# A key buffer for self attention, and key stacks loaded at another place in the program

## The chip, the cores and the metric

The kernel runs on the eight cores of one Trainium2 chip. Each core computes one of the eight batch elements, with the same program and without talking to the others. The time is that of the slowest core, in microseconds on the device. Each core has TensorE (matmuls), VectorE, ScalarE and GpSimd for the rest, and SyncE, which here only issues DMAs and waits for them.

## The reference

Four transformer-like layers are applied to x (256 tokens of 128 features per core), with a context of 1601 tokens. Layers 0 to 2 each have self attention, cross attention over the context, and a feed-forward part; layer 3 is attention over the context with a router over experts. What matters here is the cross attention of layers 0 to 2, with 16 heads of 8 features:

```python
q = (h @ w_q + b_q).reshape(B, L, H, D)
kv = (ctx @ w_kv + b_kv).reshape(B, Lc, 2, H, D)
scores = jnp.einsum('bqhd,bkhd->bhqk', q, k) / jnp.sqrt(D)
attn = softmax(scores)          # layer 2: over the 16 largest only
o = jnp.einsum('bhqk,bkhd->bqhd', attn, v)
```

In layer 1 the queries and keys of self and cross attention are also rotated by a table of cosines and sines.

## The kernel before

The program is a row of blocks with a barrier of all engines between them. For each of layers 0 to 2 there is `stage_between` (the output projection and feed-forward part of the layer before, the norm and the projections of the next one), `stage_attention(..., "self", vs)`, and for layers 0 and 1 `stage_attention(..., "cross")`; the cross attention of layer 2 and all of layer 3 are `stage_last`. Within a block each engine runs its own list of instructions, and semaphores join them. The self attention block ends with `Onward`: output projection, norm, and the projection of the cross queries, in six waves over two halves of the tokens, with some matmuls without a use (`keep_warm`) at its end, 14 of them, or 18 in layer 1.

Keys are held as key stacks. A float32 key is split into three bfloat16 parts, and for each of 8 head pairs the products of the parts take 48 rows (`STACK`), once in partitions 7 to 54 and once in 71 to 118. For the 1601 context keys these rows are built by way of DRAM: GpSimd splits a chunk of 400 or 401 keys (`split_k`, into `k3`, which the order listings call k_48 and k_66), SyncE stores the parts in `kc_dram` with three DMAs (`store_k`, line 170), four chunks per layer (`C_CHUNKS`), each after its semaphore `kp0` or `kp1`; `kst0` and `kst1` count what has landed. The keys of layer 0 are made in the self attention block of layer 0, those of layers 1 and 2 in the cross attention block of the layer before.

The loads from `kc_dram` into the SBUF tensor `k_flat` (`k_st` in the listings) stand in `Onward.sp` (line 867): 8 DMAs, for each 48 rows of two head pairs with all 1601 keys, so runs of 3202 bytes. They wait for the last score matmuls of the self attention (`x_done`), since the self attention keeps its own 256 keys in the same tensor, and, in layer 0, for the stores. SyncE then waits for their landing before the block's end:

```python
sp.wait_ge(s["loaded"].sem, s["loaded"].at(32 * NG))
```

What follows are the functions that the diff touches.

## Time and profile before

| | us |
|---|---|
| median of 3 runs | 851.35 (846.11 to 852.29) |
| span of the profiled execution, slowest core | 844.8 |
| spans of the eight cores | 835.0 to 844.8 |
| busy in the span: TensorE | 670.1 (79%) |
| VectorE | 521.4 (62%) |
| ScalarE | 492.5 (58%) |
| GpSimd | 95.1 (11%) |

The profiled execution has no time recorded beside its span; the median stands 6.55 us above that span. The span runs from the first to the last instruction of one core. On core 0 the self attention block of layer 0 ends, and its cross attention begins, at about 108 us; for layer 1 this is 306.5 us; `stage_last` begins at 499 us; `stage_between` from layer 0 to layer 1 runs from 226.5 to 253.7 us.

In the listings PE is TensorE, DVE VectorE, ACT ScalarE, POOL GpSimd, and SP SyncE; a q behind it means its queue of instructions. L999 is the end of an attention block, L664 that of `stage_between`.

### The profile page before, as it was taken

What the parts mean: (1) busy time and instruction counts of PE and PEld (TensorE: products, weight loads), DVE (VectorE), ACT (ScalarE), POOL (GpSimd) and SP (SyncE); (2) the same over time, 40 slices, a digit from 0 to 9 for tenths busy, and PEclk for the clock granted to TensorE, in tenths of its full rate; (3) what the DMA queues carried; (4) which work ended last, traced back from release to release, by engine and by line L of the source; (5) the groups of instructions that cost most, each with busy time, mean ns of one, the idle gap of its engine ahead of it and who ended that gap; (6) DMA issues with size and microseconds to landing.
All of it is one profiled execution on the core that took longest, in us unless ns stands there. A gap on an engine that the chain in (4) does not pass through costs nothing. (4 is left out here: it accounts for less than half of the span.)

```text
span 844.8 us, 15752 instructions; the slowest of 8 cores (835.0 to 844.8 us)
## 1 busy us (share of the span) xinstructions
PE 670.1 (79%) x6250; PEld 380.9 (45%) x6250; DVE 521.4 (62%) x990; ACT 492.5 (58%) x975; POOL 95.1 (11%) x219
## 2 busy tenths in 40 slices
PE   0689579999888879999898874486685677798995
PEld 0546234544464534544483531144443444554674
DVE  4364265777254447778234429999999988941213
ACT  0347137767644627777653745686668687565433
POOL 5005005400011112200001200000000000000000
PEclk9899979999988999999969996588787869799877
DMA  7132831300004361500000270000000000000000
GB/s 224 41 121 89 145 119 46 74 2 3 13 1 170 62 173 26 95 2 2 1 1 1 37 191 31 0 2 1 1 2 2 1 1 1 1 2 2 0 4 4
DMA packets 18075, 35.68 MB, mean 42 GB/s; under 512 B 2316, under 2 KB 13906, under 8 KB 16978
## 3 DMA queue, kind: packets, MB, share of 16 engines
q1 hardware_dynamic: 18002, 34.68, 15.6%
q8 instruction: 50, 0.82, 0.4%
q14 instruction: 23, 0.19, 0.1%
HBM read 26.34 MB, written 8.33 MB: 41 GB/s over the span
## 5 line engine op out<-in xcount | busy, mean ns | idle before, releaser
L1353 DVE TENSOR_REDUCE mpart<-ring 128x1 f32<-128x400 f32 (+2 forms) x352 | 167.9, 528 | 80.0 <-PE ring L1126 78.6
L1300 ACT ACTIVATE prob<-xa_ps 128x512 f32<-128x512 f32 (+1 forms) x256 | 149.2, 596 | 42.6 <-PE xa_ps L1195 35.9
L1126 PE MATMUL ring<-k_st,q_st 128*128 128x400 bf16 (+2 forms) x352 | 93.6, 332 | 15.5 <-ACT q_st L1279 10.3
L1195 PE MATMUL xa_ps<-q_st,k_st 128*128 128x256 bf16 (+1 forms) x512 | 98.6, 280 | 1.1 <-ACT prob L1300 0.7
L1971 ACT ACTIVATE prob<-xa_ps 128x512 f32<-128x512 f32 (+1 forms) x104 | 61.3, 606 | 40.6 <-PE xa_ps L1759 40.0
L1206 PE MATMUL xa_ps<-prob,va 128*9 128x128 f32 (+1 forms) x1664 | 81.6, 275 | 0.0
L1755 PE MATMUL xa_ps<-neg_id,un 128*128 128x128 bf16 (+1 forms) x416 | 46.8, 243 | 33.2 <-ACT prob L1971 32.2
L1887 ACT ACTIVATE un<-s_sb 128x1601 fp8e4<-128x1601 f32 x31 | 47.4, 1534 | 33.6 <-DVE s_sb L2247 33.6
L2238 DVE MAX8 mpart<-s_sb 128x8 f32<-128x1601 f32 x32 | 56.8, 1814 | 5.1 <-ACT s_sb L1897 5.1
L1897 ACT ACTIVATE s_sb<-ring 128x400 f32<-128x400 f32 (+1 forms) x128 | 58.7, 525 | 1.4 <-PE ring L1608 0.4
L2247 DVE MATCH_REPLACE8 s_sb<-m8b,s_sb 128x1601 f32<-128x1601 f32 x32 | 57.7, 1810 | 0.0
L2241 DVE MATCH_REPLACE8 s_sb<-mpart,s_sb 128x1601 f32<-128x1601 f32 x32 | 57.7, 1810 | 0.0
L2244 DVE MAX8 m8b<-s_sb 128x8 f32<-128x1601 f32 x32 | 56.9, 1814 | 0.0
L1755 PEld LDWEIGHTS xa_ps<-neg_id,un 128*128 128x128 fp8e4 (+1 forms) x416 | 30.0, 110 | 56.1 <-ACT prob L1971 38.1
L1195 PEld LDWEIGHTS xa_ps<-q_st,k_st 128*128 128x128 bf16 (+1 forms) x512 | 34.3, 99 | 45.7 <-issue 33.2
L1126 PEld LDWEIGHTS ring<-k_st,q_st 128*128 128x128 bf16 x352 | 34.1, 100 | 43.9 <-ACT q_st L1279 16.7
L1608 PE MATMUL ring<-k_st,q_st 128*128 128x400 bf16 (+1 forms) x128 | 42.2, 402 | 14.0 <-ACT s_sb L1897 10.3
L1206 PEld LDWEIGHTS xa_ps<-prob,va 128*9 128x9 f32 (+1 forms) x1664 | 26.4, 88 | 52.2 <-issue 29.4
L182 ACT ACT_TABLE_LOAD x22 | 28.2, 1283 | 35.6 <-PEq L999 20.3
L1759 PE MATMUL xa_ps<-q_st,k_st 128*128 128x256 bf16 (+1 forms) x208 | 45.9, 308 | 0.0
L1770 PE MATMUL xa_ps<-prob,va 128*9 128x128 f32 (+1 forms) x832 | 45.5, 302 | 0.0
L1279 ACT ACTIVATE q_st<-ring 64x512 bf16<-64x512 f32 x40 | 23.6, 591 | 33.0 <-PE ring L1149 25.1
(311 smaller groups left out, 1035.3 us busy)
## 6 DMA issues: line engine op xcount, KB each, us to landing
k_st<-kc_dram SPq DMA_DIRECT2D x24, 300.2 KB, 9.5
table<-in_rope SPq DMA_DIRECT2D x3, 1601.0 KB, 8.7
kc_dram<-k SPq DMA_DIRECT2D x9, 300.0 KB, 3.4
ctx_t<-in_ctxT SPq DMA_DIRECT2D x3, 800.5 KB, 5.3
w<-in_w SPq DMA_DIRECT2D x1, 2048.0 KB, 9.7
w<-in_w SPq DMA_DIRECT2D x1, 1856.0 KB, 8.1
kc_dram<-k SPq DMA_DIRECT2D x9, 200.0 KB, 4.5
w<-in_w SPq DMA_DIRECT2D x1, 1664.0 KB, 9.3
```

What stands on the lines that cost most here:

```text
L1126: nc.tensor.matmul(ring_ps[:, r % BANKS, 0:w], p.q_st[:, hf, 2 * t + pl, qt * P:(qt + 1) * P], k_st[:, t, pl, c0:c0 + w], start=True, stop ...
L1195: last = nc.tensor.matmul(out, k_st[:, t, pl, keys], p.q_st[:, :, 2 * t + pl, qt * P:(qt + 1) * P], start=True, stop=True)
L1206: last = nc.tensor.matmul(av_ps[32 * k:32 * k + VW, n % 4, :], va[0:sizes[j], 0, j, G * t + k, :], prob[0:sizes[j], s % NPROB, k * P:(k + ...
L1300: nc.scalar.activation(prob[0:size, s % NPROB, :], x_ps[0:size, s % XBANKS, :], ACT.Exp, scale=HEAD_SCALE).then_inc(g["exp"].sem, 1)
L1353: nc.vector.tensor_reduce(mpart[:, n % 4, row, c:c + 1], ring_ps[:, r % BANKS, 0:chunks[c][1]], AX.X, ALU.max).then_inc(g["red"].sem, 1)
L1755: nc.tensor.matmul(x_ps[0:sizes[j], s % XBANKS, k * P:(k + 1) * P], un[:, n % 2, k, keys], p.neg_id[:], start=k == 0, stop=False, skip_gro ...
L1897: nc.scalar.activation(s_sb[:, q % 4, c0:c0 + w], ring_ps[:, r % BANKS, 0:w], ACT.Copy).then_inc(g["rout"].sem, 1)
L1971: nc.scalar.activation(prob[0:size, s % NPROB, :], x_ps[0:size, s % XBANKS, :], ACT.Exp, scale=HEAD_SCALE).then_inc(g["exp"].sem, 1)
L2238: ins = nc.vector.max(best, sc)
L2241: ins = nc.vector.match_replace(sc, best, sc, -BIG)
L2244: ins = nc.vector.max(m8b[:, half, :], sc)
L2247: ins = nc.vector.match_replace(sc, m8b[:, half, :], sc, -BIG)
```

## The change

Self attention gets a tensor of its own for its 256 keys (`k_self`). The loads from `kc_dram` leave `Onward`. A new function `load_keys` loads one chunk of keys with two DMAs, one for each half of the partitions: 48 rows of all 8 head pairs, 400 or 401 keys each, so runs of 802 or 800 bytes. It is called in two places: for layers 1 and 2 four times at the start of `stage_between`, ahead of the rotation table; for layer 0 in the self attention block behind the store of each chunk, after a wait for that store's landing. SyncE no longer waits for the loads; TensorE does, at the start of the cross attention block and of `stage_last`.

```diff
+        self.k_self = self.sb("k_self", [P, 2 * NG, T], BF16)
...
+def load_keys(p, sp, layer, c):
+
+    c0, w = C_CHUNKS[c]
+    for hf in range(2):
+        rows = slice(HALF * hf + STACK_AT, HALF * hf + STACK_AT + STACK)
+        dst = p.k_flat[rows, :].rearrange("r (h c) -> r h c", h=NH // 2)[:, :, c0:c0 + w]
+        sp.dma_start(dst, p.kc_dram[layer % 2, :, hf, :, c0:c0 + w].rearrange("h r c -> r h c")).then_inc(p.sig("k_loaded").sem, 16)
...
     def sp(self, sp):
         p, s = self.p, self.s
+        if self.layer is not None:
+            for c in range(len(C_CHUNKS)):
+                load_keys(p, sp, self.nxt, c)
         if self.rope:
             sp.dma_start(self.table[:], p.io["rope"][:, :, 0:T]).then_inc(s["tab"].sem, 16)
...
-    def sp(self, sp, x_done, stores):
-        p, s = self.p, self.s
-        k_st = p.k_flat[:].rearrange("p (t h c) -> p t h c", t=NG, h=2)
-        sp.wait_ge(x_done.sem, x_done.at(2 * NU))
-        for st in stores:
-            sp.wait_ge(st.sem, st.at(96))
-        for t in range(NG):
-            for hf in range(2):
-                sp.dma_start(k_st[HALF * hf + STACK_AT:HALF * hf + STACK_AT + STACK, t], p.kc_dram[self.layer % 2, 2 * t:2 * t + 2, hf].rearrange("h r c -> r h c")).then_inc(s["loaded"].sem, 16)
-        sp.wait_ge(s["loaded"].sem, s["loaded"].at(32 * NG))
...
-            p.k_flat[:, 0:NKB * 2 * NG * T].rearrange("p (t h c) -> p t h c", t=NKB * NG, h=2)
+            p.k_self[:].rearrange("p (t h) c -> p t h c", h=2)
...
                 for b, c in kstore_at.get(k, []):
                     store_keys(b, c)
+                    if not cross:
+                        sp.wait_ge(g[f"kst{c % 2}"].sem, g[f"kst{c % 2}"].at(48 * (c // 2 + 1)))
+                        load_keys(p, sp, layer, c)
...
-            if onward:
-                onward.sp(sp, g["x"], [g["kst0"], g["kst1"]] if ahead else [])
...
             nc.tensor.matmul(av_ps[:].rearrange("p u c -> p (u c)"), p.zero[:, 0:P], p.zero[:], start=True, stop=True)
+            if cross:
+                pe.wait_ge(p.sig("k_loaded").sem, p.sig("k_loaded").at(128))
```

On SyncE, in the self attention block of layer 0, the last two chunks' stores, the loads and the start of the cross attention block stood like this (before):

```order
L170 DMA kc_dram<-k_48 128x3x400 [waits at_kp0]
L170 DMA kc_dram<-k_48 128x2x400
L170 DMA kc_dram<-k_48 128x400
L170 DMA kc_dram<-k_48 128x3x400 [waits at_kp1]
L170 DMA kc_dram<-k_48 128x2x400
L170 DMA kc_dram<-k_48 128x400
L867 DMA k_st<-kc_dram 48x2x1601 [waits at_kst1,at_kst0,at_x]
L867 DMA k_st<-kc_dram 48x2x1601 x7
L999 UNCONDITIONAL_BRANCH [waits at_wnext,on_loaded]
```

And now:

```order
L171 DMA kc_dram<-k_49 128x3x400 [waits at_kp0]
L171 DMA kc_dram<-k_49 128x2x400
L171 DMA kc_dram<-k_49 128x400
L180 DMA k_st<-kc_dram 48x8x400 [waits at_kst0]
L180 DMA k_st<-kc_dram 48x8x400
L171 DMA kc_dram<-k_49 128x3x400 [waits at_kp1]
L171 DMA kc_dram<-k_49 128x2x400
L171 DMA kc_dram<-k_49 128x400
L180 DMA k_st<-kc_dram 48x8x400 [waits at_kst1]
L180 DMA k_st<-kc_dram 48x8x400
L1001 UNCONDITIONAL_BRANCH [waits at_wnext]
```

Each chunk's two loads, with a wait for its stores ahead of them, now stand between its stores and the next chunk's; the block's end no longer waits for `loaded`.

On SyncE, from the end of the cross attention of layer 0 through `stage_between` to the start of the self attention of layer 1, before:

```order
L999 UNCONDITIONAL_BRANCH [waits at_kst1,at_kst0]
L668 UNCONDITIONAL_BRANCH [waits barrier_Pool_Activation_PE_DVE_SP_release]
L649 DMA bt_table<-in_rope 128x2x256
L664 UNCONDITIONAL_BRANCH [waits at_tab]
L1078 UNCONDITIONAL_BRANCH [waits barrier_Pool_Activation_PE_DVE_SP_release]
L1092 DMA w<-in_w 128x3712
```

And now:

```order
L1001 UNCONDITIONAL_BRANCH [waits at_kst1,at_kst0]
L681 UNCONDITIONAL_BRANCH [waits barrier_Pool_Activation_PE_DVE_SP_release]
L180 DMA k_st<-kc_dram 48x8x401 x2
L180 DMA k_st<-kc_dram 48x8x400 x6
L662 DMA bt_table<-in_rope 128x2x256
L677 UNCONDITIONAL_BRANCH [waits at_tab]
L1079 UNCONDITIONAL_BRANCH [waits barrier_Pool_Activation_PE_DVE_SP_release]
L1093 DMA w<-in_w 128x3712
```

The eight loads stand ahead of the rotation table, which VectorE and GpSimd read later in the same block.

## Rows read from the trace of the kernel before

**Rows 1.** Spans and mean granted clock of the cores: the slowest one.

```profile
core 0: 844.8 us, clock 0.880
```

**Rows 2.** TensorE's timeline, layer 0, end of self attention: start, length, [idle before <-releaser].

```profile
95.67 3.19 PE L176 MATMUL ring<-place,id_bf 128*128 128x512 bf16 x14
108.03 0.58 PE L1221 MATMUL xa_ps<-zero 1*128 1x512 bf16 x1 [9.17 <-PEq L999]
108.54 1.46 PE L1149 MATMUL ring<-q_parts,place 128*128 128x256 bf16 x6
```

**Rows 3.** SyncE's waits at the ends of self attention, layers 0 and 1: total, times, longest.

```profile
SPq L999 <- DMA k_st<-kc_dram: 13.8, 1, 13.8
...
SPq L999 <- DMA k_st<-kc_dram: 14.3, 1, 14.3
```

**Rows 4.** TensorE's timeline, layer 1, end of self attention.

```profile
302.19 4.05 PE L176 MATMUL ring<-place,id_bf 128*128 128x512 bf16 x18
306.54 0.37 PE L1221 MATMUL xa_ps<-zero 1*128 1x512 bf16 x1 [0.30 <-PEq L999]
```

**Rows 5.** SyncE's timeline, layer 1: the issues of the key loads.

```profile
286.76 3.65 SPq L867 DMA_DIRECT2D k_st<-kc_dram  x8
```

**Rows 6.** SyncE's timeline, layer 0: first and last chunk's stores, key loads.

```profile
65.84 1.45 SPq L170 DMA_DIRECT2D kc_dram<-k  x3
...
83.91 1.43 SPq L170 DMA_DIRECT2D kc_dram<-k  x3
90.04 3.66 SPq L867 DMA_DIRECT2D k_st<-kc_dram  x8
```

**Rows 7.** DMA issues at 226.5 and at 253.5 to 254.4: KB each, us to landing.

```profile
bt_table<-in_rope SPq DMA_DIRECT2D x1, 256.0 KB, 3.0
...
w<-in_w SPq DMA_DIRECT2D x1, 1856.0 KB, 8.1
vec<-in_v SPq DMA_DIRECT2D x1, 13.0 KB, 8.9
```

**Rows 8.** Busy time by stretches: last three columns PEclk, DMA share, GB/s.

```profile
67.00:68.00 1.00, 0.58 (x6) 0.29 (x3) 0.93 (x4) 1.00 (x3) 0.09 (x1) 1.00 0.98 308
69.00:70.00 1.00, 0.94 (x9) 0.49 (x6) 0.93 (x3) 0.96 (x4) 0.94 (x2) 1.00 0.08 16
...
90.00:92.00 2.00, 1.62 (x11) 0.90 (x9) 0.81 (x4) 0.59 (x3) 0.00 (x0) 1.00 0.44 115
92.00:94.00 2.00, 1.71 (x10) 0.91 (x8) 0.85 (x4) 0.68 (x2) 0.00 (x0) 1.00 1.13 183
...
102.00:104.00 2.00, 0.00 (x0) 0.00 (x0) 0.00 (x0) 0.00 (x0) 0.00 (x0) 0.50 1.07 160
106.00:108.00 2.00, 0.00 (x0) 0.00 (x1) 0.00 (x0) 0.01 (x1) 0.00 (x0) 0.50 0.05 6
...
482.00:484.00 2.00, 1.60 (x26) 1.30 (x26) 0.14 (x1) 1.32 (x2) 0.00 (x0) 1.00 0.90 200
502.00:504.00 2.00, 1.79 (x7) 0.50 (x6) 0.00 (x0) 1.71 (x5) 0.00 (x0) 1.00 1.01 396
```

**Rows 9.** DMA issues at 66.9 and at 90.5: KB each, us to landing.

```profile
kc_dram<-k SPq DMA_DIRECT2D x1, 100.2 KB, 3.8
...
k_st<-kc_dram SPq DMA_DIRECT2D x1, 300.2 KB, 5.5
```

**Rows 10.** Timelines of SyncE and VectorE, stage_between from layer 0 to 1.

```profile
226.45 0.66 SPq L649 DMA_DIRECT2D bt_table<-in_rope  x1
...
246.61 0.29 DVE L555 TENSOR_TENSOR bt_f<-bt_f,bt_table 128x128 f32<-128x128 f32 x1 [1.77 <-ACT bt_fk L543]
253.13 0.29 DVE L567 TENSOR_TENSOR k_parts<-bt_fk,k_parts 128x128 bf16<-128x128 f32 x1
```

**Rows 11.** VectorE's timeline, first reductions of cross attention, layers 0 and 1.

```profile
111.83 7.80 DVE L1353 TENSOR_REDUCE mpart<-ring 128x1 f32<-128x401 f32 x16 [16.88 <-PE ring L1126]
...
309.51 5.87 DVE L1353 TENSOR_REDUCE mpart<-ring 128x1 f32<-128x401 f32 x12 [8.45 <-PE ring L1126]
```

More of the change, by code:

```diff
@@ L710, in __init__ @@
         self.s.update(bias=p.sig("op_bo"), op=p.sig("op_mm"), res=p.sig("op_read"), x=p.sig("op_x"), proj=p.sig("pj_mm"), f=p.sig("pj_pf"),
-                      dchain=p.sig("pj_chain"), dparts=p.sig("pj_parts"), loaded=p.sig("on_loaded"))
+                      dchain=p.sig("pj_chain"), dparts=p.sig("pj_parts"))
         extra = 1 if self.biased else 0
@@ L714, in __init__ @@
         self.totals = dict(bmm=extra, bias=1, op=NC, res=NC, x=NC, mean=NC, xc=NC, sq=NC, var=NC, rv=2 * NC, rstd=NC, diag=NC, bc=NC, xn=NC, h=NC, proj=NC * self.per,
-                           f=NC * self.per, dchain=split, pchain=split, dparts=1, pparts=1, loaded=32 * NG)
+                           f=NC * self.per, dchain=split, pchain=split, dparts=1, pparts=1)
     def waves(self, first, upto):
@@ L999, in stage_attention @@
     with ExitStack() as ctx:
-        NKB = NQ
         k_st = p.k_flat[:, 0:2 * NG * S].rearrange("p (t h c) -> p t h c", t=NG, h=2) if cross else \
-            p.k_flat[:, 0:NKB * 2 * NG * T].rearrange("p (t h c) -> p t h c", t=NKB * NG, h=2)
+            p.k_self[:].rearrange("p (t h) c -> p t h c", h=2)
         va = p.va[:, layer % 2:layer % 2 + 1] if cross else vs
@@ L1391, in stage_attention @@
         totals.update(mx=NU)
+        p.sig("k_loaded").passed(128)
     if table is not None:
@@ L1589, in _ @@
             pe.wait_ge(g["zero"].sem, g["zero"].at(1))
+            pe.wait_ge(p.sig("k_loaded").sem, p.sig("k_loaded").at(128))
             nc.tensor.matmul(av_ps[:].rearrange("p u c -> p (u c)"), p.zero[:, 0:P], p.zero[:], start=True, stop=True)
```

## The prediction

> **What bounds the kernel now.** I read the spans of the cores first: core 0 is the slowest, 844.8 us [rows 1], and all working below is on its trace. The chain of waits is of no help here, since it only reaches back into the last stage; so I went to the two places where the change acts, the ends of the self attention stages and the feed-forward stages between layers, and looked at each engine's timeline there. What counts at each end is which engine arrives last at the barrier.
>
> Layer 0: TensorE is done with its last warming matmuls at 95.67 + 3.19 = 98.86 us, and then stands idle for 9.17 us before the cross attention stage begins at 108.03 [rows 2]. The queue's waits say why: SyncE sat 13.8 us on the landing of k_st<-kc_dram, the key stacks [rows 3]. Layer 1: TensorE ends at 302.19 + 4.05 = 306.24 and starts again at 306.54, after 0.30 us, though the same loads were issued there as well [rows 4]. Its onward work is simply longer than the load: eight issues from 286.76 on, 3.65 us [rows 5], then a wait of 14.3 us [rows 3], so landed at 304.7. Layer 2 shows the same picture as layer 1 (no gap). So of three loads only that of layer 0 costs anything: about 9 us at most are to be had, in one place.
>
> Why layer 0 is late: its keys are written by this same stage, the last chunk's stores are issued at 83.91, and the loads only at 90.04, when these have landed [rows 6].
>
> **The change, part by part.**
>
> *Own key buffer.* The copies that fill it are the same instructions into another tensor: 0 us. What it gives is that loads into k_st no longer wait for the self attention's matmuls.
>
> *Layer 0: loads by chunk.* SyncE now does, four times in a row: three stores, a wait for their landing, two loads. Two things follow. The next chunk's stores stand behind that wait and behind the two loads on SyncE, and their packets stand behind the loads' 600 KB in the DMA queue. That a queue is served in order is seen at 253.71: a transfer of 13 KB landed after 8.9 us because 1856 KB were ahead of it [rows 7]. The term needs the length of one such round:
>
> - from a load's issue to its first data: issue at 90.04 [rows 6], data from about 91.1; 1.1 us.
> - the load's data. 2.46 MB took from 91.1 to 106.0 with the engines full (share 1.13 and 1.07 at 183 and 160 GB/s, 0.05 after 106; a share of 0.44 from 90 to 92 puts the first data at 91.1 [rows 8]), 14.9 us, 3.7 us a chunk. But now a packet has 802 bytes and not 3202. The trace has such packets in the stores: 308 GB/s at a share of 0.98, against 396 GB/s at 1.01 for the 6404-byte packets of the last stage's inputs [rows 8]. Per packet and engine that is 41.6 against 32.4 ns for 802 bytes, 9.2 ns dearer. A load's 3202 bytes take 14.9 x 16 / 768 = 310 ns; four small packets add 3 x 9.2 = 28 ns, 9%. So 4.0 us a chunk, 16.2 us in all.
> - the stores' data, 600 KB at 308 GB/s: 1.9 us.
> - from their last data to the landing: first chunk, issued last at 66.9, landed 3.8 us later [rows 9], at 70.7, data over soon after 69.0 (share 0.08 from then on [rows 8]): 1.6 us. The last chunk took 90.04 - 83.91 = 6.1 us in all against 4.9 of the first [rows 6], so I take 2.0 us.
>
> One round is 1.1 + 4.0 + 1.9 + 2.0 = 9.0 us. In the kernel before, the first and the last of the four chunks are stored at 65.84 and 83.91 [rows 6], 6.0 us a chunk, so the rounds are longer than GpSimd's pace and the queue sets it. Chunk 0 lands at 70.7, and the others at 79.7, 88.7 and 97.7. GpSimd's split of the last chunk waits for chunk 1's landing (79.7); it is ready at 83.9 now and would be needed at 89.7: nothing. The last pair of loads is issued at 97.7 and lands 6.3 us later: before, the second DMA of the first pair, issued at 90.5, took 5.5 us [rows 9], which is 6.0 from the first issue, and 0.3 more for the small packets. That makes 104.0 us. SyncE itself is through at 98.6, just ahead of TensorE. The barrier then opens at about 99.2, TensorE comes to its new wait at once, and the first placing matmul starts at 104.0 and not at 108.54 [rows 2]: 4.5 us won, less 0.1 for the semaphore: **-4.4 us**. TensorE still idles 5 us ahead of it, so its slow start (clock at 0.50 in the idle stretch, [rows 8]) stays as it is.
>
> What the load rate is bound by decides this term. The rows show 160 to 183 GB/s for layer 0's loads to 48 partitions and 396 for loads to 128 [rows 8]. By the Trainium skill (SBUF — State Buffer, section Door 1: The DMA port swizzle) a transfer's bandwidth depends on how many of 16 ports its partitions reach, and 48 partitions of one half reach eight, which would be 217 GB/s, half of 435. By that an estimate for a chunk is 2.8 us and for a round 7.8, and the last load would land near 99.4, hardly later than TensorE. The trace shows less than this figure, so the sum goes by the rows.
>
> *Layer 1: loads in the feed-forward stage.* They stand ahead of the rotation table on SyncE's queue and in the DMA queue. Before, the table was issued at 226.45 [rows 10], landed after 3.0 us [rows 7], and VectorE first used it at 246.61 [rows 10], GpSimd a little earlier; some 17 us of slack. Now: 226.45 + 1.1 + 16.2 + 0.7 (256 KB) + 2.0 = 246.5. GpSimd splits one piece against VectorE's three and is long done; VectorE's chain is the one that ends the stage, at 253.13 + 0.29 = 253.42 [rows 10], so every microsecond after 246.61 is lost one to one. Nominally nothing is; but the landing is within 0.1 us of the need, and only the late side counts: **+0.4 us**, between 0 and 3.8 (35% slower packets). TensorE's wait in the cross stage passes at once, and the weights of the next layer, issued after the barrier, find the queue empty.
>
> *Layer 2: loads in the feed-forward stage.* No table there and no DMA in the self attention that follows; the wait of the last stage passes: 0 us. SyncE's removed waits at the ends of layers 1 and 2 give nothing either, as TensorE arrived last there.
>
> Sum: 844.8 - 4.4 + 0.4 = 840.8 us of span. The profile gives no time of its own beside the span; the median 851.35 is 6.55 above it. So **847.4 us**.
>
> **Rivals.**
>
> *All of layer 0's load is hidden.* The cover is 98.86 us; the last pair must land by 99.2, so a round may take 7.4 us and not 9.0. For it: the first pairs at the last load ran at 200 GB/s in layer 2 [rows 8]; packets of stores and loads might share the engines better than one after another. Against it: the rate on rows of layer 0, and the orderly landing of queued transfers [rows 7]. It gives: placing at 99.7 and not 108.54, 8.8 us; and TensorE is warm: VectorE's first reduction came 3.80 us after the stage's start in layer 0 and 2.97 in layer 1 [rows 4, 11], 0.8 more. 844.8 - 9.6 + 0.4 + 6.55 = 842.1. The Trainium skill (DMA: Bandwidth & Descriptors, Rules for kernel authors) says to issue a load early and to wait for it late, which is this case; here it holds only if nothing else stands in that queue.
>
> *The small packets are dear, and the table is late: slower.* One mechanism, the load's data time. If it grows by a factor f over the 14.9 us, layer 0 loses 14.8 (f - 1.09) of its 4.4 us, and VectorE in layer 1 waits 14.9 (f - 1.09) longer for the table. It decides from f = 1.24: 29.7 x 0.15 = 4.4. For it: loads are already far below the 396 GB/s, the cause isn't visible, and reads of 802 bytes at odd places may be worse than writes. Against it: 9% is what the stores' packets show. At f = 1.4: 847.0 + 29.7 x 0.31 = 856.2 us.
>
> *The change does nothing at layer 0:* the rounds drag to 10 us, so that the last load lands at 108 as before: 851.4. It lies inside the range.
>
> **How the numbers follow.** Forecast (partly hidden, 844 to 850) 0.56; all hidden 0.16; nothing at layer 0 0.13; slower 0.15, of which a third over 860. A measurement of this kernel tells about 1%, 8.5 us, from no change. All hidden is -1.09%, so most of its chance counts as faster: 0.15; slower by over 1% 0.05; within it 0.80. The range: the low end is the all hidden case, 841.8; the high end is f = 1.35 (layer 0 saves 0.5, table 3.8 late), 854.7.
>
> **What the profile after would show.** Stores of chunks 1 to 3 in layer 0 issued about 9 us apart, not 6.0; TensorE's first placing matmul in cross attention at 104, with a wait on k_st<-kc_dram of about 5 us; VectorE's rotation in the feed-forward stage of layer 1 at 246.6 plus the small shift; gaps of 0.3 us at the ends of layers 1 and 2. I am wrong if loads and stores overlap in the queue, or if an 802-byte load packet costs much more or less than a quarter of 310 ns plus 9.

## The result: 0.4% slower

The changed kernel takes 851.13 us (median of 20 runs, 849.39 to 854.75), the kernel before 848.51 us (20 runs). The ratio is 1.0037, 95% interval 1.0026 to 1.0049. I had predicted 847.4 us, 4.0 us below the 851.35 us that was known then. The measured time lies in my range (841.8 to 854.7), but the kernel became slower and not faster. The three runs known then had a median 2.8 us above that of the twenty, so the whole range stood that much too high. Timed once more beside the experiments below (e0) it lost twice as much: ratio 1.0074.

One run's time is that of its slowest core, and the cores of one run differ by some 10 us. Each run lists the spans of all eight; the mean over cores and runs differs between two kernels with a standard error of 0.2 to 0.6 us, so below I give this *mean span* against the kernel before, timed beside it on the same chip. For that second timing it is +5.0 us (847.8 against 842.8). The experiments ran on three chips: e1 to e5, e8, e10 and e11 on one, e0, e6, e7, e9 and e12 to e15 on a second, e16 and e17 on a third; for the first timing the chip is not on record.

### The profile after

SyncE's timeline in layer 0, core 0 (start, length, instruction), against [rows 6]: stores and loads now alternate.

```profile
65.54 1.44 SPq L171 DMA_DIRECT2D kc_dram<-k  x3
70.76 0.85 SPq L180 DMA_DIRECT2D k_st<-kc_dram  x2
71.66 1.58 SPq L171 DMA_DIRECT2D kc_dram<-k  x3
80.14 0.84 SPq L180 DMA_DIRECT2D k_st<-kc_dram  x2
81.02 1.57 SPq L171 DMA_DIRECT2D kc_dram<-k  x3
89.40 0.83 SPq L180 DMA_DIRECT2D k_st<-kc_dram  x2
90.28 1.59 SPq L171 DMA_DIRECT2D kc_dram<-k  x3
99.47 0.83 SPq L180 DMA_DIRECT2D k_st<-kc_dram  x2
```

Chunk 0 lands at 70.76, as predicted (70.7). The rounds are 9.38, 9.26 and 10.07 us and not 9.0, so the last pair is issued at 99.47. TensorE's timeline on the same core, against [rows 2]:

```profile
95.39 3.18 PE L186 MATMUL ring<-place,id_bf 128*128 128x512 bf16 x14
100.79 0.37 PE L1223 MATMUL xa_ps<-zero 1*128 1x512 bf16 x1 [2.22 <-PEq L1001]
107.16 1.46 PE L1151 MATMUL ring<-q_parts,place 128*128 128x256 bf16 x6 [5.99 <-DMA k_st<-kc_dram]
```

The one wait of 9.17 us has become two: 2.22 us for SyncE, which comes late to the barrier, and 5.99 us for the last load. The placing matmul starts at 107.16, not at 104.0. Core 6 shows what the others can look like: rounds of 11.76, 11.21 and 10.99 us (the loads are issued at 69.56, 81.32, 92.53 and 103.52).

```profile
103.52 0.84 SPq L180 DMA_DIRECT2D k_st<-kc_dram  x2
```

In the feed-forward stage of layer 1, core 0, against [rows 10]: SyncE's two lines, its wait, and VectorE's first use of the table.

```profile
224.76 6.03 SPq L180 DMA_DIRECT2D k_st<-kc_dram  x8
231.21 1.75 SPq L662 DMA_DIRECT2D bt_table<-in_rope  x1
```

```profile
SPq L677 <- DMA bt_table<-in_rope: 13.4, 1, 13.4
```

```profile
246.45 0.29 DVE L565 TENSOR_TENSOR bt_f<-bt_f,bt_table 128x128 f32<-128x128 f32 x1 [4.90 <-DMA bt_table<-in_rope]
```

The table is used 21.6 us after the stage's start, where I had it landing after 20.05. VectorE's idle time ahead of it is 4.90 us and was 1.77: it would have been there 18.5 us after the start. That need differs from core to core in the kernel before as well: core 7's stage starts at 223.2, and VectorE comes to the table 18.0 us later, where core 0 has 20.2.

```profile
241.26 0.29 DVE L555 TENSOR_TENSOR bt_f<-bt_f,bt_table 128x128 f32<-128x128 f32 x1 [1.77 <-ACT bt_fk L543]
```

The load's data explain the landing (last three columns: granted clock, DMA share, GB/s): 136 to 148 GB/s between 228 and 242 us, against 160 to 183 in [rows 8].

```profile
228.00:230.00 2.00, 1.74 (x9) 0.97 (x8) 1.29 (x7) 1.05 (x5) 0.00 (x0) 0.86 1.16 141
236.00:238.00 2.00, 1.84 (x15) 1.49 (x13) 1.44 (x5) 1.21 (x2) 0.00 (x0) 1.00 1.15 148
240.00:242.00 2.00, 1.65 (x8) 0.89 (x8) 1.18 (x5) 0.93 (x3) 0.00 (x0) 1.00 1.15 136
244.00:246.00 2.00, 2.00 (x13) 1.04 (x12) 0.00 (x0) 0.66 (x3) 0.00 (x0) 1.00 0.18 52
```

From the start of the loads' first packet to the end of their last, the data of this stage take 17.9 us in the mean of the eight cores (15.5 to 19.5), and 14.9 us with packets of 3202 bytes (e6 below): a factor 1.20, where I had 1.09. TensorE idles longer ahead of layer 1's self attention, and its clock comes back later: it is at 0.50, which is 1.2 of its 2.4 GHz, after an idle time of 5.12 us that was 1.80.

```profile
253.78 0.58 PE L1223 MATMUL xa_ps<-zero 1*128 1x512 bf16 x1 [5.12 <-PEq L677]
```

```profile
252.00:254.00 2.00, 0.23 (x1) 0.10 (x1) 1.32 (x5) 0.26 (x1) 0.00 (x0) 0.61 0.00 0
254.00:256.00 2.00, 2.00 (x8) 0.66 (x7) 0.00 (x0) 1.22 (x2) 0.00 (x0) 0.50 0.50 104
256.00:258.00 2.00, 2.00 (x10) 1.23 (x10) 0.69 (x1) 0.07 (x1) 0.00 (x0) 0.50 0.83 334
258.00:260.00 2.00, 2.00 (x12) 0.83 (x11) 0.24 (x1) 1.11 (x2) 0.00 (x0) 0.68 0.93 383
```

Stage lengths as means over the eight cores of a profile, from the first instruction of one stage to that of the next: *L0* is self attention and cross attention of layer 0, *B+S* the feed-forward stage of layer 1 and the self attention behind it. All other stages are as before within 1 us.

| profile | L0, us | B+S, us |
|---|---|---|
| before | 181.6 | 80.3 |
| after, first timing | 182.5 | 83.4 |
| after, second timing | 183.9 | 84.3 |

Each length is that of one profiled execution, and profiles of kernels with the same code in these stages scatter: L0 from 182.5 to 186.0 us in the six with these rounds at layer 0, B+S from 78.5 to 81.7 us in the eleven with the table in time and 20 warming matmuls. So the mean spans carry the argument, and the lengths show in which stage a difference sits.

### The profile page after: what moved, and what is told of

Read it like the earlier page. It is cut to its first block and busy times, and to the rows that moved or that the text cites. A ratio compares the mean times of both kernels' runs of the same rounds, so it can differ in the third digit from the quotient of the medians.

```text
span 848.8 us, 15749 instructions; the slowest of 8 cores (838.0 to 848.8 us)
## 1 busy us (share of the span) xinstructions
PE 670.8 (79%) x6250; PEld 381.5 (45%) x6250; DVE 521.4 (61%) x990; ACT 492.3 (58%) x975; POOL 95.3 (11%) x219
## 5 line engine op out<-in xcount | busy, mean ns | idle before, releaser
L1357 DVE TENSOR_REDUCE mpart<-ring 128x1 f32<-128x400 f32 (+2 forms) x352 | 167.7, 527 | 83.0 <-PE ring L1128 81.5
L1208 PE MATMUL xa_ps<-prob,va 128*9 128x128 f32 (+1 forms) x1664 | 81.7, 275 | 0.0
L1197 PE MATMUL xa_ps<-q_st,k_st 128*128 128x256 bf16 (+1 forms) x416 | 79.2, 277 | 0.9 <-ACT prob L1304 0.6
L1128 PE MATMUL ring<-k_st,q_st 128*128 128x400 bf16 (+1 forms) x256 | 71.6, 345 | 5.9 <-ACT q_st L1283 4.0
L1614 PE MATMUL ring<-k_st,q_st 128*128 128x400 bf16 (+1 forms) x128 | 42.1, 402 | 14.8 <-ACT s_sb L1903 11.2
L1765 PE MATMUL xa_ps<-q_st,k_st 128*128 128x256 bf16 (+1 forms) x208 | 46.0, 308 | 0.0
L1197 PEld LDWEIGHTS xa_ps<-q_st,k_st 128*128 128x128 bf16 (+1 forms) x416 | 27.4, 99 | 39.0 <-issue 29.6
L1274 ACT ACTIVATE q_st<-ring 3x256 bf16<-3x256 bf16 x80 | 29.7, 372 | 22.8 <-PE ring L1140 22.2
```

The source lines that it names most:

```text
L1128: nc.tensor.matmul(ring_ps[:, r % BANKS, 0:w], p.q_st[:, hf, 2 * t + pl, qt * P:(qt + 1) * P], k_st[:, t, pl, c0:c0 + w], start=True, stop ...
L1197: last = nc.tensor.matmul(out, k_st[:, t, pl, keys], p.q_st[:, :, 2 * t + pl, qt * P:(qt + 1) * P], start=True, stop=True)
L1208: last = nc.tensor.matmul(av_ps[32 * k:32 * k + VW, n % 4, :], va[0:sizes[j], 0, j, G * t + k, :], prob[0:sizes[j], s % NPROB, k * P:(k + ...
L1357: nc.vector.tensor_reduce(mpart[:, n % 4, row, c:c + 1], ring_ps[:, r % BANKS, 0:chunks[c][1]], AX.X, ALU.max).then_inc(g["red"].sem, 1)
```

## The experiments

| run | ratio (95%) | mean span | L0 | B+S |
|---|---|---|---|---|
| e0_after_again | 1.0074 (1.0053 to 1.0094) | +5.0 | 183.9 | 84.3 |
| e1_table_first | 1.0040 (1.0017 to 1.0064) | +2.6 | 183.7 | 79.9 |
| e2_layer0_only | 1.0030 (1.0011 to 1.0048) | +2.0 | 184.7 | 80.0 |
| e3_layer0_undone | 1.0034 (1.0014 to 1.0054) | +3.7 | 183.1 | 83.6 |
| e4_lag_one | 0.9954 (0.9936 to 0.9971) | -3.1 | 178.0 | 81.6 |
| e5_warm | 1.0045 (1.0028 to 1.0062) | +3.2 | 183.0 | 81.5 |
| e6_long_between | 1.0036 (1.0019 to 1.0053) | +1.9 | 186.0 | 80.1 |
| e7_end_nowait | 1.0002 (0.9987 to 1.0016) | -0.4 | 182.4 | 79.7 |
| e8_end_chunk | 1.0034 (1.0015 to 1.0053) | +2.7 | 184.6 | 81.7 |
| e9_lag_long | 0.9952 (0.9934 to 0.9971) | -3.7 | 179.7 | 78.5 |
| e10_hidden | 0.9915 (0.9895 to 0.9936) | -7.7 | 173.7 | 79.9 |
| e11_lag_long_warm | 0.9922 (0.9904 to 0.9940) | -5.4 | 178.6 | 78.5 |
| e12_aligned | 0.9980 (0.9967 to 0.9994) | -0.8 | 176.5 | 84.5 |
| e13_lag_aligned_warm | 0.9882 (0.9864 to 0.9899) | -8.5 | 173.9 | 78.8 |
| e14_before_warm | 0.9982 (0.9967 to 0.9997) | -1.0 | 182.1 | 78.6 |
| e15_end_aligned | 1.0028 (1.0011 to 1.0045) | +0.9 | 181.9 | 80.4 |
| e16_aligned_table_first | 0.9960 (0.9945 to 0.9974) | -4.6 | 176.7 | 79.6 |
| e17_aligned_pitch | 0.9967 (0.9954 to 0.9981) | -2.6 | 176.5 | 83.4 |

### Each part alone

**e1_table_first**: in the feed-forward stage the table goes ahead of the loads.

```diff
+        if self.rope:
+            sp.dma_start(self.table[:], p.io["rope"][:, :, 0:T]).then_inc(s["tab"].sem, 16)
         if self.layer is not None:
             for c in range(len(C_CHUNKS)):
                 load_keys(p, sp, self.nxt, c)
         if self.rope:
-            sp.dma_start(self.table[:], p.io["rope"][:, :, 0:T]).then_inc(s["tab"].sem, 16)
             sp.wait_ge(s["tab"].sem, s["tab"].at(16))
```

> The changed kernel with one edit: in the feed-forward stage of layer 1 the rotation table is issued ahead of the eight key loads. Theory A (the loss sits where the table waits behind the loads: VectorE starts its rotation late, about 1.5 us, TensorE idles 5 us at the stage's end and starts the self attention of layer 1 on the low clock, about 1.5 us more; layer 0 is about even): ratio to the kernel before 1.000, the stage at 27.3 us and not 28.5 on most cores, self attention of layer 1 at 53.1 and not 55 to 56.5. Theory B (the loss sits in layer 0, in the rounds of stores and loads, and what layer 1 shows is chance of the clock): ratio 1.0037 as before, self attention of layer 1 still at 55 on most cores.

**e2_layer0_only**: layers 1 and 2 load as before the change, at the end of self attention. `load_long` has the four lines of the loop that the change removes, with 3202-byte packets.

```diff
-        if self.layer is not None:
-            for c in range(len(C_CHUNKS)):
-                load_keys(p, sp, self.nxt, c)
...
+            if not cross and layer > 0:
+                sp.wait_ge(g["x"].sem, g["x"].at(2 * NU))
+                load_long(p, sp, layer)
+                sp.wait_ge(p.sig("k_loaded").sem, p.sig("k_loaded").at(128))
```

> Only layer 0's part of the change: its keys are loaded chunk by chunk behind each store, while layers 1 and 2 load at the end of self attention as before, with SyncE's waits (the own key buffer stays). Theory A: ratio 1.000, within 0.001. Theory B: 1.0037. My prediction's own sum for this part was 4.4 us less, ratio 0.995.

**e3_layer0_undone**: layer 0 loads as before the change, with SyncE's wait.

```diff
-                    if not cross:
-                        sp.wait_ge(g[f"kst{c % 2}"].sem, g[f"kst{c % 2}"].at(48 * (c // 2 + 1)))
-                        load_keys(p, sp, layer, c)
-            if cross and ahead:
+            if ahead:
                 for k in range(2):
                     sp.wait_ge(g[f"kst{k}"].sem, g[f"kst{k}"].at(96))
+            if layer == 0 and not cross:
+                load_long(p, sp, layer)
+                sp.wait_ge(p.sig("k_loaded").sem, p.sig("k_loaded").at(128))
```

> The other part alone: loads of layers 1 and 2 at the start of the feed-forward stages, 802-byte packets, table behind them; layer 0 loads at the end of self attention as before (3202-byte runs, SyncE waits for landing). Theory A: ratio 1.0037, 3 us slower. Theory B: 1.000.

**e0_after_again**: the changed kernel once more; no edit.

> The changed kernel itself, timed once more beside the others of this set, since the parts alone did not add up: the mean span of the cores rose by 2.0 us with the edit at layer 0 alone, by 3.7 us with the loads between layers alone, but the changed kernel stood only 2.6 us above the kernel before. If the two costs add (they lie in different stages), this run gives 848.9 + 5.7 = 854.6 us, ratio 1.0067, and the first timing was low. If they overlap, because a core that lost time at layer 0 meets the clock's low stretch elsewhere, it gives 851.5 us, ratio 1.003, and the mean span of the cores is 2.5 us above the one before.

Both parts lose: layer 0 +2.0 us alone (e2), the loads between the layers +3.7 us (e3), and together +5.0 us (e0): they add within the uncertainty. With the table first only layer 0's part is left (e1, B+S 79.9). Theory A, by which the whole loss was the table, failed in e1 and e2, and theory B, by which it was all at layer 0, in e3. The first timing lost less than the two parts together, and why stays open: in its one profile L0 is 1.4 us shorter than in e0 (rounds of 9.9 us, mean of all cores, against 10.2) and B+S 0.9 us (on two of its eight cores the table is in time, in e0 on none), and profiles of one form differ by as much.

### Layer 1: the table

**e6_long_between**: 3202-byte packets in the stage between, table still last.

```diff
         if self.layer is not None:
-            for c in range(len(C_CHUNKS)):
-                load_keys(p, sp, self.nxt, c)
+            load_long(p, sp, self.nxt)
```

> The changed kernel, but the loads between layers use packets of 3202 bytes, as before the change, and still stand ahead of the rotation table. Theory P (the small packets are what makes the table late): data take 14.9 us and not 17.9, the eight issues 3.7 us and not 6.0, so the table lands 18.7 us after the stage's start and not 21.6, just when VectorE is there in a stage with a high clock (18.1 after the start) and in time in one with a low clock (20.2). The feed-forward stage and the self attention behind it take 80.5 us together, as in the kernel before, and not 83.3; the mean span falls by about 3 us against the changed kernel, ratio to the kernel before 1.001. Theory Q (the rate in this stage is low for another reason than the packet's size): data still take 17 to 18 us, the two stages take 83 us, ratio 1.003 to 1.006, as the changed kernel.

SyncE's timeline in that stage, core 0:

```profile
221.36 3.64 SPq L188 DMA_DIRECT2D k_st<-kc_dram  x8
225.41 0.66 SPq L669 DMA_DIRECT2D bt_table<-in_rope  x1
```

Theory P holds: B+S is 80.1 and not 84.3. The table is issued 4.1 us after the stage's start and not 6.5, and on core 0 VectorE uses it 18.6 us after it. That the mean span is still +1.9 is layer 0's part, which I had forgotten in the ratio I expected there.

**e5_warm**: 40 warming matmuls at that stage's end, not 20.

```diff
-        keep_warm(p, self.stat[:, 3, :], 20 if self.rope else 14)
+        keep_warm(p, self.stat[:, 3, :], 40 if self.rope else 14)
```

> The changed kernel with 40 warming matmuls at the end of the feed-forward stage of layer 1, not 20, so that TensorE works through most of its 5 us wait for the late table. Theory K (of the 4.3 us that the late table costs on this chip, 2.5 are the wait itself and the rest is TensorE's low clock after a longer idle time): the low stretch behind the stage's start goes, self attention of layer 1 falls from 55.3 to 53.5 us or less, ratio from 1.0074 to 1.005 or below. Theory L (the low stretches come whatever TensorE does, and only their place shifts): both stages still take 84 us together, ratio 1.007 to 1.009, since on cores where the table is in time the added matmuls delay the stage's end by up to 3 us.

TensorE's timeline, core 0: it works until 251.68 and starts the next stage at 251.98.

```profile
242.88 8.80 PE L194 MATMUL bt_stat<-place,id_bf 128*128 128x512 bf16 x40
251.98 0.37 PE L1231 MATMUL xa_ps<-zero 1*128 1x512 bf16 x1 [0.30 <-PEq L685]
```

Self attention of layer 1 falls from 55.3 to 52.0 us, the granted clock stays at 1.00 in its first microseconds on seven of eight cores, and the mean span is 1.8 us below e0's (on another chip). Theory K holds, but the low clock isn't special to the late table: **e14_before_warm**, the kernel before with 28 such matmuls, gains as well.

> The kernel before the change, with 28 warming matmuls at the end of the feed-forward stage of layer 1 and not 20. If closing TensorE's gap of 1.8 us is worth 1.6 to 2.2 us by itself, as the step from 0.9952 to 0.9922 says, the ratio is 0.998; if that step came from something else, it is 1.000.

In the kernel before TensorE idles 1.8 us ahead of that self attention, and in its first 5 us the granted clock is 0.66 to 0.70 in the mean on seven of the eight cores; with the gap down to 0.3 us it is 1.00 on all eight.

So of the 4.3 us between e0 (84.3) and the kernels with the table in time (80.0), I get by subtraction 3.0 us of wait (B+S with TensorE kept busy: 81.5 in e5 against 78.5 in e11 below) and 1.3 us of longer low clock. The wait is the larger part; the split itself is rough, as these are single profiles, each good to about 1 us.

### Layer 0: which part of a round

**e7_end_nowait**: no rounds. All loads behind the landing of the last store, 3202-byte packets; only TensorE waits for them. Between the layers the table is first, as in e1.

```diff
-                    if not cross:
-                        sp.wait_ge(g[f"kst{c % 2}"].sem, g[f"kst{c % 2}"].at(48 * (c // 2 + 1)))
-                        load_keys(p, sp, layer, c)
-            if cross and ahead:
+            if ahead:
                 for k in range(2):
                     sp.wait_ge(g[f"kst{k}"].sem, g[f"kst{k}"].at(96))
+            if layer == 0 and not cross:
+                load_long(p, sp, layer)
```

> At layer 0 all eight loads are issued after the last store has landed, as in the kernel before and with its 3202-byte packets, but into the new buffers, so that SyncE does not wait for them at the stage's end, only TensorE ahead of its first placing matmul. Between layers the table stands ahead of the loads (as in the run with the table first). Theory I (the interleaving by chunk is itself the loss: four store and load rounds one behind the other): loads issued at 90 land at 106 as in the kernel before; TensorE's first placing matmul is there at 106 to 107 on core 0, and the self attention and cross attention of layer 0 take 181.6 less about 1.5 us, against 183.6 with the rounds by chunk; ratio 0.998 to 1.000, 2 to 3 us faster than the run with the table first. Theory C (contention of the last loads with the context and the large table that are issued behind them is what costs): these are issued at 99 here too and share the queues with the last 7 us of loads, so the loads land at 109 or later, the two stages take 184 us, and the ratio is 1.003 to 1.005.

**e8_end_chunk**: the same with the four loads by chunk, and so 802-byte packets (table first here too).

```diff
-                    if not cross:
-                        sp.wait_ge(g[f"kst{c % 2}"].sem, g[f"kst{c % 2}"].at(48 * (c // 2 + 1)))
-                        load_keys(p, sp, layer, c)
+                    if not cross and c == 3:
+                        for d in range(4):
+                            sp.wait_ge(g[f"kst{d % 2}"].sem, g[f"kst{d % 2}"].at(48 * (d // 2 + 1)))
+                        for d in range(4):
+                            load_keys(p, sp, layer, d)
```

> As the run with the loads at the end and no wait on SyncE (ratio 1.0002), but with the four loads by chunk, in 802-byte packets, all issued after the last store has landed. Theory P (802-byte packets cost 20% in the data time, 17.9 us and not 14.9, as the trace of the changed kernel shows between the layers): the keys land 3 us later, the self attention and cross attention of layer 0 take 185.4 us together and not 182.4, mean span of the cores 845.4, ratio 1.0035. Then packets explain as much of the loss at layer 0 as the rounds do. Theory I (only the rounds one behind the other cost): the same as with the long packets, ratio 1.000.

Core 0's timelines, SyncE's load line and then TensorE's, first of e7, then of e8:

```profile
85.76 4.05 SPq L188 DMA_DIRECT2D k_st<-kc_dram  x8
```

```profile
96.51 0.37 PE L1231 MATMUL xa_ps<-zero 1*128 1x512 bf16 x1 [0.30 <-PEq L1010]
102.48 1.46 PE L1159 MATMUL ring<-q_parts,place 128*128 128x256 bf16 x6 [5.60 <-DMA k_st<-kc_dram]
```

```profile
88.09 6.29 SPq L180 DMA_DIRECT2D k_st<-kc_dram  x8
```

```profile
95.58 0.37 PE L1234 MATMUL xa_ps<-zero 1*128 1x512 bf16 x1 [0.30 <-PEq L1010]
106.79 1.46 PE L1162 MATMUL ring<-q_parts,place 128*128 128x256 bf16 x6 [10.84 <-DMA k_st<-kc_dram]
```

From the first load's issue to the placing matmul it is 16.7 us in e7 and 18.7 in e8, over all cores 17.7 and 20.1; the data themselves, from the first packet's start to the last one's end, take 15.6 and 17.9 us, a factor 1.15. The mean span differs by 3.1 us (each against the kernel before on its own chip), as theory P had it. e7 alone seemed to say that the rounds are the loss (theory I); e8 takes that back. With the same small packets, four rounds (e1, +2.6) cost neither more nor less than loading everything at the end (e8, +2.7): the early loads won back nothing.

**e4_lag_one**: a chunk is loaded one store later, so that SyncE never waits for the store it has just issued; the table first.

```diff
-                        sp.wait_ge(g[f"kst{c % 2}"].sem, g[f"kst{c % 2}"].at(48 * (c // 2 + 1)))
-                        load_keys(p, sp, layer, c)
+                        for d in ([] if c == 0 else [c - 1] if c < 3 else [2, 3]):
+                            sp.wait_ge(g[f"kst{d % 2}"].sem, g[f"kst{d % 2}"].at(48 * (d // 2 + 1)))
+                            load_keys(p, sp, layer, d)
```

> Table first, and in layer 0 each chunk's loads are issued one chunk later, behind the next chunk's stores, so that no store waits on SyncE for the landing of the one before. If the rounds (store, landing, load, and the next store behind it in both queues) are what makes the last load late, then the stores keep GpSimd's pace (66, 71, 76, 84 to 86 us), the last pair of loads is issued at about 90 to 91, behind chunk 2's pair, and lands near 98 to 99, TensorE starts placing at 99.7 with no wait to speak of: about 8 to 9 us less than before, ratio 0.990. If the loads themselves are what takes the time whatever their order (16.2 to 18 us of data beside the stores), it still waits some us: ratio 0.994 to 0.997.

Against e1 the mean span falls by 5.7 us. On core 0 SyncE stores again at GpSimd's pace and isn't late to the barrier any more (below). TensorE still waits 3.9 us for the last loads in the mean of the eight cores, so the expectation's second case held: the loads' own time remains.

```profile
84.92 1.45 SPq L171 DMA_DIRECT2D kc_dram<-k  x3
91.00 7.84 SPq L180 DMA_DIRECT2D k_st<-kc_dram  x4
```

```profile
99.82 0.37 PE L1233 MATMUL xa_ps<-zero 1*128 1x512 bf16 x1 [0.30 <-PEq L1010]
```

**e9_lag_long** adds to e4 the edit of e6, and **e11_lag_long_warm** to that 28 warming matmuls in the line of e5.

> At layer 0 the load of a chunk is issued one store later (so SyncE never waits for the store that it has just issued), as in the run at 0.9954; between layers the table is first and the loads have 3202-byte packets. If the table's landing was all that the loads between layers cost, this is the same as that run: 845 us, ratio 0.995. If the 2.3 us less of issue time and the 3 us less of transfer help elsewhere in these stages, it is 1 to 2 us below it, 0.993 to 0.994.

> The best version so far (loads at layer 0 one store later, table first and long packets between layers, ratio 0.9952) with 28 warming matmuls at that stage's end and not 20, which closes TensorE's last gap of 1.8 us there. Theory K (a gap brings the clock down for 2 to 3 us): the dip behind the stage's start goes, mean span 1 to 1.5 us lower, ratio 0.9935 to 0.994. Theory L: no change, 0.995.

e9 is the same as e4 within the uncertainty, so with the table first the packets between the layers don't matter. e11 is 1.7 us better than e9 in the mean span (on another chip), of which e14 shows 1.0 without the change; in B+S of their one profile each the two are equal, at 78.5 us.

**e10_hidden**: what is to be had at all. As e9, but with `src=0` the loads of chunks 1 to 3 read chunk 0's columns, so this kernel leaves out the keys of chunks 1 to 3 in layer 0's cross attention and its results are not the reference's. The same bytes move in the same packets, and nothing waits for the last stores.

```diff
-                        for d in ([] if c == 0 else [c - 1] if c < 3 else [2, 3]):
-                            sp.wait_ge(g[f"kst{d % 2}"].sem, g[f"kst{d % 2}"].at(48 * (d // 2 + 1)))
-                            load_keys(p, sp, layer, d)
+                        for d in [[], [0, 1], [2, 3], []][c]:
+                            sp.wait_ge(g["kst0"].sem, g["kst0"].at(48))
+                            load_keys(p, sp, layer, d, 0)
```

> How much there is to be had at layer 0 at all. As the version with loads one store later and long packets between layers, but the layer 0 loads of chunks 1 to 3 read the columns of chunk 0 from DRAM (so layer 0's cross attention works on the wrong keys), which have long landed; so the same bytes are loaded in the same packets, the last pair behind the third store and ahead of the fourth, and nothing waits for the last stores. If the idle time of TensorE ahead of the cross attention is the whole price, the placing matmul is there 0.8 us after the barrier, the two stages of layer 0 fall from 181.6 (before) by the mean wait of the eight cores, 7.5 us, and 0.8 us of cold start, to 173.3; mean span 834, ratio 0.988. If the transfers that now lie beside the self attention slow its engines, or the clock takes the time back later, it is 0.992 or above.

TensorE, core 0: no wait is left.

```profile
97.60 0.37 PE L1232 MATMUL xa_ps<-zero 1*128 1x512 bf16 x1 [0.30 <-PEq L1009]
97.91 0.83 PE L1160 MATMUL ring<-q_parts,place 128*128 128x256 bf16 x6
```

L0 173.7 us (expected 173.3) and mean span -7.7 us: the idle time of TensorE is the whole price, and transfers beside self attention cost its engines nothing that shows (that stage takes 56.2 us, and 56.3 in e7, where the loads begin only behind the last store). The ratio came out at 0.9915 and not 0.988; the 8.3 us that the expectation itself works out are 0.990.

### Where a packet starts

**e12_aligned**: only the layout of the keys in DRAM is changed; `load_keys` reads the same columns that `store_k` writes.

```diff
-        self.kc_dram = dram("kc_dram", (2, NH // 2, 2, STACK, S), BF16)
+        self.kc_dram = dram("kc_dram", (2, NH // 2, 2, STACK, 2048), BF16)
...
-                store_k(sp, p.kc_dram[key_layer % 2], slice(c0, c0 + w), k3[:, c % 2, :, 0:w], g[f"kst{c % 2}"])
+                store_k(sp, p.kc_dram[key_layer % 2], slice(512 * c, 512 * c + w), k3[:, c % 2, :, 0:w], g[f"kst{c % 2}"])
```

> The changed kernel, with one thing more: a row of the keys in DRAM is 4096 bytes long and not 3202, and chunk c stands at byte 1024 c of it, so every packet of the stores and loads by chunk starts at a multiple of 1024 bytes in DRAM. Number and size of packets stay 802 and 800 bytes. Theory N (the 20% of the small packets come from their number): the loads between the layers still run at 142 to 148 GB/s and take 17.9 us, ratio 1.007. Theory S (they come from where a packet starts): data time 15 to 16 us, the table lands 19 to 20 us after the stage's start and not 21.6, the feed-forward stage and the self attention of layer 1 take 81.5 us together and not 84, each round of layer 0 is half a microsecond shorter (183.9 falls to 182), ratio 1.001 to 1.003. The Trainium skill (DMA: Bandwidth & Descriptors, How a descriptor splits into AXI transactions) says that a descriptor whose start is not a multiple of 256 bytes fetches the bytes below it too; an estimate from that page, with 127 bytes lost per packet on the average, is 1.19 for four small packets against a long one, and 1.05 if the small ones start at such multiples and the long one does not.

**e15_end_aligned**: the same edit in e8.

> The version with all four loads of layer 0 by chunk behind the last store (ratio 1.0034, mean span 2.7 us above the kernel before), with the keys in DRAM laid out at multiples of 1024 bytes. Theory N: the same, 1.003. Theory S: the packets' price of 3.1 us falls to under 1 us, self attention and cross attention of layer 0 take 182.5 to 183 us together and not 184.6, ratio 1.000 to 1.001.

The changed kernel with this layout is a little *faster* than the one before (0.9980, interval 0.9967 to 0.9994). Against e0 on the same chip the mean span falls by 5.8 us, and L0 by 7.4 us to 176.5. But neither theory was right. The loads did not get faster: between the layers they run at 131 to 142 GB/s on core 0 of e12 (busy time by stretches),

```profile
224.00:226.00 2.00, 2.00 (x19) 1.96 (x19) 0.57 (x5) 1.61 (x7) 0.00 (x0) 1.00 1.13 139
232.00:234.00 2.00, 1.68 (x9) 1.10 (x10) 0.97 (x4) 1.03 (x3) 0.00 (x0) 1.00 1.17 131
```

and over the eight cores their data take 18.7 us, in e0 18.6. B+S stays at 84.5; in e15 the loads take 20.0 us from issue to placing matmul, in e8 20.1. So the price of small loads is not where they start; what is left is that they are small and many. The Trainium skill (DMA: Bandwidth & Descriptors, How a descriptor splits into AXI transactions) lets a read that starts off a multiple of 256 bytes pay for the bytes below it. The expectation's estimate from that page also counts the three cycles a packet that its section Why small descriptors are slow states (with the lost bytes alone it would be 1.12 and 0.96), and by it aligned small loads would have cost 5%. These loads differ from that, and the measurement decides. It is the **stores** that gain. The DMA issues of chunks 1 to 3 on core 0 (KB each, median us from issue to landing), in e7 and then in e15, with nothing else in the queue in either; behind each, a stretch in which such stores flow:

```profile
kc_dram<-k SPq DMA_DIRECT2D x3, 300.0 KB, 4.3
kc_dram<-k SPq DMA_DIRECT2D x3, 200.0 KB, 4.9
kc_dram<-k SPq DMA_DIRECT2D x3, 100.0 KB, 5.2
...
65.00:66.00 1.00, 0.75 (x21) 0.62 (x21) 1.00 (x4) 0.68 (x2) 0.67 (x2) 1.00 0.99 295
```

```profile
kc_dram<-k SPq DMA_DIRECT2D x3, 300.0 KB, 2.9
kc_dram<-k SPq DMA_DIRECT2D x3, 200.0 KB, 2.8
kc_dram<-k SPq DMA_DIRECT2D x3, 100.0 KB, 2.9
...
65.00:66.00 1.00, 0.67 (x19) 0.55 (x21) 1.00 (x4) 0.76 (x2) 0.59 (x2) 1.00 0.99 296
```

Over all cores the last chunk's stores land 5.2 us after the last issue in e7 and 2.2 us in e15. In the changed kernel, where they stand behind a load, it is 8.4 us in e0 for the pieces of 200 KB on core 0 and 5.8 in e12; the rounds are 10.2 and 8.3 us over all cores. The first and the last pair of loads of e12 on core 0, three rounds apart:

```profile
67.19 1.48 SPq L180 DMA_DIRECT2D k_st<-kc_dram  x2
...
92.38 0.83 SPq L180 DMA_DIRECT2D k_st<-kc_dram  x2
```

Three rounds shorter by 1.9 us and a last pair of 7.0 us in place of 7.6 make 6.3 us. e15 has no rounds, so it gains the landing once: 2.7 us of L0 against e8, 1.8 us of mean span (on another chip).

What in the old layout holds the stores back is not settled. There a packet starts off a multiple of 256 bytes, and it also ends where the next chunk's packet begins; the new layout removes both. From the issue of a chunk's third store to its landing e7 takes 4.9, 6.5, 6.6 and 5.6 us for chunks 0 to 3 and e15 3.3, 2.5, 4.1 and 2.6 (means of the eight cores): chunk 0, stored before its neighbours, gains least, but it gains too.

**e16_aligned_table_first** is e12 with the edit of e1, and **e17_aligned_pitch** is e12 with rows of 4352 bytes (2176 in place of 2048).

> The changed kernel with keys in DRAM at multiples of 1024 bytes (ratio 0.998) and, besides, the rotation table ahead of the loads between the layers. If the two losses of the change were the stores' landing at layer 0 and the late table in layer 1 and nothing else, this one removes the second as well: self attention and cross attention of layer 0 176.5 us, feed-forward stage and self attention of layer 1 80.3 us, as in the kernel before, and not 84.5; mean span 5 us below the kernel before, ratio 0.993 to 0.994. If the table's place matters less here (its wait covers something else that is late), it is 0.996 or above.

> As the changed kernel with aligned packets (ratio 0.998), but a row of the keys in DRAM is 4352 bytes long and not 4096; the packets still start at multiples of 256 bytes. If rows at a power of two hold the loads back, they run at 150 GB/s or above between the layers and not at 131 to 142, the table lands 1 us earlier or more, ratio 0.996. If the loads' rate is set by the number of packets alone, nothing changes: 140 GB/s, 0.998.

e16 takes away the late table as well: B+S 79.6, mean span -4.6 us. So the loss of the change is these two things. Its ratio is 0.9960 (0.9945 to 0.9974), less of a gain than the 0.993 to 0.994 I expected; the mean span came out near the 5 us. In e17 L0 and the rounds (8.3 us) are as in e12, so neither rows of 4096 bytes nor starts at 1024 are needed: starts at multiples of 256 do as well. Its loads between the layers run at 137 to 151 GB/s on core 0, 5% above e12, and the mean span is 1.8 us lower, but on another chip; the loads' data take 17.8 us over the eight cores, and the changed kernel's own two profiles have 17.9 and 18.6. That the row length matters for the loads is not shown.

**e13_lag_aligned_warm** puts it together: one store later, table first, aligned, 28 warming matmuls.

> The best version (loads at layer 0 one store later, table first, 28 warming matmuls; ratio 0.9922) with loads by chunk everywhere and the keys in DRAM at multiples of 1024 bytes. Theory N: 0.992, since the loads between the layers are hidden with the table first, whatever their packets are. Theory S: the last two pairs of layer 0 land up to 1 us earlier, ratio 0.991.

It is 838.49 us, ratio 0.9882 (0.9864 to 0.9899), the best version of all, and better than either theory had it (0.992 and 0.991): both moved only the loads, and it is the stores that land sooner. SyncE's and TensorE's timelines on core 0, layer 0: the last loads are issued from 82.20 on, and the placing matmul doesn't wait.

```profile
80.71 1.45 SPq L171 DMA_DIRECT2D kc_dram<-k  x3
82.20 3.27 SPq L180 DMA_DIRECT2D k_st<-kc_dram  x4
```

```profile
95.95 0.37 PE L1225 MATMUL xa_ps<-zero 1*128 1x512 bf16 x1 [0.30 <-PEq L1002]
96.26 0.83 PE L1153 MATMUL ring<-q_parts,place 128*128 128x256 bf16 x6
```

L0 is 173.9 us, as in e10: all that layer 0 had to give.

## Why the prediction was wrong

- **Only layer 0's load costs anything before**: right. e10 took it away and won 7.7 us, and layer 2's stages moved by no more than 1 us in any profile.
- **The saving at layer 0 was read off one core.** 108.54 is core 0's placing matmul; the mean over the eight cores is 105.6, and TensorE's mean idle time there is 7.5 us, not 9.17. A mean saving is 1.7 us smaller than on core 0.
- **The round of 9.0 us: the step that failed.** Over the eight cores of the six profiles with this form it is 10.2 us (8.5 to 12.4), and the last pair takes 7.5 us and not 6.3: 3 x 1.2 + 1.2 = 4.8 us. That turns -4.4 into +0.4, and with the 1.7 us of the point above into +2.1; e2 measured +2.0. Two of its terms were too small. The load's data, 4.0 us a chunk, are 17.9 / 4 = 4.5 us. The stores' landing, 2.0 us after their data, was taken from stores with no load ahead of them in the queue, and from a profile in which they land sooner than in later ones of the same code (third store of the last chunk, issue to landing, mean of eight cores: 4.3 us, in e14 5.1, in e3 5.5); it is where e12 saves 1.9 us a round.
- **802-byte loads, 9% dearer**: wrong size. I took the price of 802-byte *stores*; 802-byte loads cost 20% (17.9 against 14.9 us; at layer 0 15%). My 9.2 ns a packet also left the two shares, 0.98 and 1.01, out of the division; with them it is 8 ns, which changes nothing. The mechanism, small packets, was right, and e12 and e15 take away the rival of the odd starts.
- **Layer 1, +0.4 us**: +3.7 us alone (e3), at the far end of its bounds (3.8). The table landed 1.5 us later than I had it, and the need came earlier: VectorE's 20.16 us after the start were measured while TensorE ran for some 10 us at the low clock. Where that stretch is shorter, VectorE is there after 18.5 us (core 0 of the changed kernel) and waits 3 us. The slack was read off one core and its clock; core 7 of the same profile has 18.0 us. To this comes the low clock behind the longer idle time, roughly 1 us, which I had at 0.
- **Layer 2, 0 us**: right.
- **The slower rival** named the right mechanism, small packets and a late table, and its factor of 1.20 lies below the break-even of 1.24 that I worked out; by that sum the kernel would still have gained 4.4 - 29.7 x 0.11 = 1.1 us. The break-even was too high, since the landing of the stores and the wider need for the table weren't in it.
- **The rival of no change at layer 0** came nearest: it had rounds that drag to 10 us, and they are 10.2. It priced that at 0, and e2 measured +2.0. Its 851.4 us is close to the measured 851.13 by luck, since it starts from the 851.35 known then and has no loss in layer 1.
- **All hidden**, 9.3 us below the time before: e10, which does just that, is 7.4 us below its own kernel before. The clock's 0.8 us and the wait were read off core 0 there too.

## What to carry to other kernels

Where a queue waits for the landing of each store before it goes on, every piece pays the round trip: issue the next piece first and wait one piece later (5.7 us here). Where something waits for stores to DRAM, try a layout in which each row and chunk starts at a multiple of 256 or 1024 bytes (5.8 us here; smaller multiples were not tried). A slack read on one core at one clock is no slack: take the earliest need over all cores and both clock levels.

## What I had not expected of the hardware

- Stores of 802 and 800 bytes per packet land 5.2 us after the last issue when rows start at multiples of 3202 bytes, and 2.2 us when every packet starts at a multiple of 1024, though the data rate while they flow is the same (295 and 296 GB/s at a share of 0.99). For the loads of the same bytes the start made no difference (20.1 and 20.0 us).
- One program with the same load at layer 0 has a core whose rounds are 9.2 us and one where they are 11.3 us in one execution (cores 1 and 6 of the changed kernel). In e6 cores 4 and 5 have 12.0 us, so it is no fixed core. What sets them apart is open.
- Two timings of the same pair of kernels gave 1.0037 (1.0026 to 1.0049) and 1.0074 (1.0053 to 1.0094), further apart than their intervals. Whether the chip makes the difference is not shown.
